# The second feed-forward, its norm and the stores as one unrolled block

## The diff under test

The norm, the feed-forward and the stores become one block, `last_ffn`, in place of three. The batches are written out instead of looped over. Batch 0 is normalised and transposed first; the statistics of batch b + 1 stand in VectorE's order at tile 0 of batch b, its normalisation at tile 1, its transposes in TensorE's order behind gate and up of tile 2, and its two copies in ScalarE's order behind the Silu of tile 2. The transposes of batch 0 go to two banks of Y, those of the others to the gate and up banks that tile 3 writes next. The stores are eight of 256 KB, each issued when two more tiles of x have been added. The title of the change also names a delta rule loop of four heads a body; the diff has no line in the delta rule.

```diff
--- before.py
+++ after.py
@@ -1296,16 +1296,6 @@
                 store(a)
 
 
-def norm_phase(nc, sem, banks, keep, use):
-    with ExitStack() as ctx:
-        v, g, t, s, _ = layer_norm(nc, ctx, sem, use, keep["x"], keep["xnT"], keep["ident"], banks[0:4])
-        block = ctx.enter_context(nc.Block())
-        block.vector(lambda dve: v(dve))
-        block.gpsimd(g)
-        block.tensor(t)
-        block.scalar(s)
-
-
 def ffn(nc, sem, banks, keep, name, wg, wu, wd, inner, sg_scale=None, su_scale=None, beside=None):
 
     x, xnT = keep["x"], keep["xnT"]
@@ -1398,6 +1388,160 @@
                 body(blk, False)
 
 
+
+
+def last_ffn(nc, sem, banks, keep, out):
+
+
+
+
+
+    x, xnT, ident = keep["x"], keep["xnT"], keep["ident"]
+    wg, wu, wd, sg_scale, su_scale = keep["wg2"], keep["wu2"], keep["wd2"], keep["s_gate"], keep["s_up"]
+    tiles, TURN = FF2, 2
+    with ExitStack() as ctx:
+        def sb(n, shape):
+            return ctx.enter_context(nc.sbuf_tensor("lf_" + n, shape, FP32))
+        sg, hid = sb("sg", [P, 2, T]), sb("hid", [P, 2, T])
+        stats, mv = sb("stats", [P, 2, CH, 6]), sb("mv", [P, 2, CH, 2])
+        ve, rstd, half = sb("ve", [P, 2, CH]), sb("rstd", [P, 2, CH]), sb("half", [P, CH])
+        xn = sb("xn", [P, 2, CH, C])
+        GATE, UP, Y = banks[0:2], banks[2:4], banks[4:8]
+        gate_ready, up_ready, silu_done, hid_ready = (sem(f"ff2_{n}") for n in ("gate", "up", "silu", "hid"))
+        down_done, y_ready, y_added, written = sem("ff2_down"), sem("ff2_y"), sem("ff2_y_added"), sem("written")
+        stats_done, var_ready, rstd_ready, xn_ready = sem("lf_stats"), sem("lf_var"), sem("lf_rstd"), sem("lf_xn")
+        turned, stored, const = sem("lf_turned"), sem("lf_stored"), sem("lf_const")
+        block = ctx.enter_context(nc.Block())
+
+        def halves(b):
+
+            return (Y[0], Y[1]) if b == 0 else (GATE[(TURN + 1) % 2], UP[(TURN + 1) % 2])
+
+        @block.tensor
+        def _(pe):
+            def turn(b):
+                pe.wait_ge(xn_ready, b + 1)
+                if b:
+                    pe.wait_ge(silu_done, (b - 1) * tiles + TURN)
+                    pe.wait_ge(hid_ready, (b - 1) * tiles + TURN)
+                for h in range(CK):
+                    for j in range(CH):
+                        last = nc.tensor.transpose(halves(b)[h][:, j * P:(j + 1) * P], xn[:, b % 2, j, h * P:(h + 1) * P], ident[:])
+                last.then_inc(turned, 1)
+
+            def gate_up(b, i):
+                n = b * tiles + i
+                if i == 0:
+                    pe.wait_ge(stored, CK * (b + 1))
+                if i == TURN + 1 and b + 1 < B:
+                    pe.wait_ge(stored, CK * (b + 2))
+                if n >= 2:
+                    pe.wait_ge(silu_done, n - 1)
+                for h in range(CK):
+                    last = nc.tensor.matmul(GATE[i % 2][:], wg[:, h, i * P:(i + 1) * P], xnT[:, h, b * T:(b + 1) * T], start=(h == 0), stop=(h == CK - 1))
+                last.then_inc(gate_ready, 1)
+                if n >= 2:
+                    pe.wait_ge(hid_ready, n - 1)
+                for h in range(CK):
+                    last = nc.tensor.matmul(UP[i % 2][:], wu[:, h, i * P:(i + 1) * P], xnT[:, h, b * T:(b + 1) * T], start=(h == 0), stop=(h == CK - 1))
+                last.then_inc(up_ready, 1)
+
+            def down(b, i):
+                pe.wait_ge(hid_ready, b * tiles + i + 1)
+                if i == 0 and b:
+                    pe.wait_ge(y_added, b * CH)
+                for n in range(CH):
+                    last = nc.tensor.matmul(Y[n][:, 0:C], hid[:, i % 2, n * P:(n + 1) * P], wd[:, i, :], start=(i == 0), stop=(i == tiles - 1))
+                    if i == tiles - 1:
+                        last.then_inc(y_ready, 1)
+                if i < tiles - 1:
+                    last.then_inc(down_done, 1)
+            turn(0)
+            for b in range(B):
+                for i in range(tiles):
+                    gate_up(b, i)
+                    if i == TURN and b + 1 < B:
+                        turn(b + 1)
+                    if i:
+                        down(b, i - 1)
+                down(b, tiles - 1)
+
+        @block.scalar
+        def _(act):
+            def store(b):
+                act.wait_ge(turned, b + 1)
+                for h in range(CK):
+                    nc.scalar.activation(xnT[:, h, b * T:(b + 1) * T], halves(b)[h][:], ACT.Copy).then_inc(stored, 1)
+            store(0)
+            for b in range(B):
+                for i in range(tiles):
+                    n = b * tiles + i
+                    act.wait_ge(gate_ready, n + 1)
+                    if n >= 2:
+                        act.wait_ge(hid_ready, n - 1)
+                    nc.scalar.activation(sg[:, i % 2, :], GATE[i % 2][:], ACT.Silu, scale=sg_scale[:, i:i + 1]).then_inc(silu_done, 1)
+                    if i == TURN and b + 1 < B:
+                        store(b + 1)
+
+        @block.gpsimd
+        def _(pool):
+            nc.gpsimd.memset(half[:], -0.5).then_inc(const, 1)
+            pool.wait_ge(const, 1)
+            for b in range(B):
+                pool.wait_ge(var_ready, b + 1)
+                if b >= 2:
+                    pool.wait_ge(xn_ready, b - 1)
+                nc.gpsimd.tensor_tensor(rstd[:, b % 2, :], ve[:, b % 2, :], half[:], ALU.pow).then_inc(rstd_ready, 1)
+
+        @block.vector
+        def _(dve):
+            def statistics(b):
+                for j in range(CH):
+                    last = nc.vector.bn_stats(stats[:, b % 2, j, :], x[:, (CH * b + j) * C:(CH * b + j + 1) * C])
+                last.then_inc(stats_done, 1)
+                dve.wait_ge(stats_done, 2 * b + 1)
+                for j in range(CH):
+                    last = nc.vector.bn_aggr(mv[:, b % 2, j, :], stats[:, b % 2, j, :])
+                last.then_inc(stats_done, 1)
+                dve.wait_ge(stats_done, 2 * b + 2)
+                nc.vector.tensor_scalar(ve[:, b % 2, :], mv[:, b % 2, :, 1], LN_EPS, None, ALU.add).then_inc(var_ready, 1)
+
+            def normalise(b):
+                dve.wait_ge(rstd_ready, b + 1)
+                if b >= 2:
+                    dve.wait_ge(turned, b - 1)
+                for j in range(CH):
+                    last = nc.vector.tensor_scalar(xn[:, b % 2, j, :], x[:, (CH * b + j) * C:(CH * b + j + 1) * C], mv[:, b % 2, j, 0:1],
+                                                   rstd[:, b % 2, j:j + 1], ALU.subtract, ALU.mult)
+                last.then_inc(xn_ready, 1)
+            statistics(0)
+            normalise(0)
+            for b in range(B):
+                for i in range(tiles):
+                    n = b * tiles + i
+                    if b + 1 < B and i == 0:
+                        statistics(b + 1)
+                    if b + 1 < B and i == 1:
+                        normalise(b + 1)
+                    dve.wait_ge(silu_done, n + 1)
+                    dve.wait_ge(up_ready, n + 1)
+                    if i >= 2:
+                        dve.wait_ge(down_done, b * (tiles - 1) + i - 1)
+                    nc.vector.scalar_tensor_tensor(hid[:, i % 2, :], UP[i % 2][:], su_scale[:, i:i + 1], sg[:, i % 2, :], ALU.mult, ALU.mult).then_inc(hid_ready, 1)
+                for n in range(CH):
+                    dve.wait_ge(y_ready, b * CH + n + 1)
+                    part = x[:, (b * CH + n) * C:(b * CH + n + 1) * C]
+                    nc.vector.tensor_tensor(part, part, Y[n][:, 0:C], ALU.add).then_inc(y_added, 1)
+
+        @block.sync
+        def _(sp):
+            for b in range(B):
+                for half_ in range(2):
+                    n = b * CH + 2 * half_
+                    sp.wait_ge(y_added, n + 2)
+                    sp.dma_start(out[n * P:(n + 2) * P, :].rearrange("(j p) c -> p j c", p=P),
+                                 x[:, n * C:(n + 2) * C].rearrange("p (j c) -> p j c", c=C)).then_inc(written, 16)
+            sp.wait_ge(written, 16 * 2 * B)
 
 
 KVH, GRP, HD = 8, 4, 8
@@ -2004,18 +2148,7 @@
                 ffn(nc, sem, banks, keep, "ff1", keep["wg1"], keep["wu1"], keep["wd1"], SPL_OUT,
                     beside=lambda inside: dequantise(nc, inside, sem, keep, ins))
             attention(nc, sem, banks, keep, ins)
-            norm_phase(nc, sem, banks, keep, 3)
-            ffn(nc, sem, banks, keep, "ff2", keep["wg2"], keep["wu2"], keep["wd2"], FF2 * P, keep["s_gate"], keep["s_up"])
-        x = keep["x"]
-        written = sem("written")
-        block = ctx.enter_context(nc.Block())
-
-        @block.sync
-        def _(sp):
-            for b in range(B):
-                sp.dma_start(out[b * T:(b + 1) * T, :].rearrange("(j p) c -> p j c", p=P),
-                             x[:, CH * b * C:CH * (b + 1) * C].rearrange("p (j c) -> p j c", c=C)).then_inc(written, 16)
-            sp.wait_ge(written, 16 * B)
+            last_ffn(nc, sem, banks, keep, out)
 
 
 def layouts(d):
```

## What the kernel has to compute

```python
x = x + attn0(layernorm(x))        # gated delta rule, 16 key heads, 32 value heads of 128
x = x + ffn0(layernorm(x))         # weights from a spline, 1024 inner channels
x = x + attn1(layernorm(x))        # causal attention, 32 query heads of 8, 8 key heads
x = x + ffn1(layernorm(x))
...
def ffn1(x):                       # 256 -> 704 -> 256, integer weights
    lin = lambda a, wq, s: a @ ((wq.astype(float32) - 128.0) * s[:, None]).T
    return lin(silu(lin(x, wq_gate, s_gate)) * lin(x, wq_up, s_up), wq_down, s_down)
def layernorm(x):                  # over the 256 channels
    return (x - mean(x)) / sqrt(var(x) + 1e-5)
```

## The kernel as it stood

| | before |
|---|---|
| time, median of 3 runs | 3123.46 us (3123.32 to 3126.64) |
| time of the profiled execution | 3109.98 us |
| its span | 3108.2 us |
| TensorE (PE) busy | 2808.2 us (90%) |
| VectorE (DVE) busy | 2166.3 us (70%) |
| ScalarE (ACT) busy | 1421.5 us (46%) |
| GpSimd (POOL) busy | 1752.5 us (56%) |
| share of the chain of waits in L1332, L1338, L1347 | 1%, 1%, 1% |

### Its profile

One profiled execution on the slowest core, in us unless ns is written; L12 is line 12 of the kernel. 1 busy time (PEld: TensorE's weight loads), 2 busy tenths in 40 slices (PEclk: granted clock), 3 DMA queues, 4 the chain that ended last, 5 costly groups with the idle time before them and its releaser, 6 DMA issues. The chain is left out here.

```text
span 3108.2 us, 62003 instructions
## 1 busy us (share of the span) xinstructions
PE 2808.2 (90%) x18884; PEld 1821.2 (59%) x18884; DVE 2166.3 (70%) x5438; ACT 1421.5 (46%) x4087; POOL 1752.5 (56%) x4461
## 2 busy tenths in 40 slices
PE   4569999999999999999999999999879959999988
PEld 3346666666666666666666666666665534444355
DVE  4568888888888887888878888888571147666431
ACT  2335555555555555555555555555351103556611
POOL 1577777777777777777777777777412033330000
PEclk9789999999999999999999999999989978999989
DMA  1112122122122122122121221221020033311000
GB/s 60 43 42 68 43 52 64 42 54 60 49 60 50 49 54 60 49 54 55 44 63 49 50 62 45 57 55 38 17 70 33 0 107 85 86 50 38 2 1 27
DMA packets 265880, 154.39 MB, mean 50 GB/s; under 512 B 219488, under 2 KB 238944, under 8 KB 264672
## 3 DMA queue, kind: packets, MB, share of 16 engines
q1 hardware_dynamic: 264384, 149.60, 18.6%
q10 hardware_dynamic: 1152, 0.69, 0.1%
HBM read 116.52 MB, written 33.29 MB: 48 GB/s over the span
## 5 line engine op out<-in xcount | busy, mean ns | idle before, releaser
L887 POOL TENSOR_TENSOR gd_tmp<-gd_W,gd_dg 128x60 f32<-128x60 f32 (+24 forms) x1984 | 547.9, 276 | 348.6 <-DMA gd_dg<-lt_blocks 197.6
L890 POOL TENSOR_TENSOR gd_W<-gd_W,gd_tmp 128x60 f32<-128x60 f32 (+24 forms) x1984 | 562.6, 284 | 155.7 <-POOL gd_tmp L887 0.2
L480 PE MATMUL bank<-xnT,gd_wvz 128*128 128x512 f32 x1024 | 482.7, 594 | 3.1 <-DVE gd_cvv L927 3.1
L927 DVE SCALAR_TENSOR_TENSOR gd_cvv<-bank,gd_cw,gd_cvv 128x511 f32<-128x511 f32 (+2 forms) x384 | 284.6, 741 | 68.0 <-ACT gd_cvv L732 65.6
L927 DVE SCALAR_TENSOR_TENSOR gd_kq<-bank,gd_cw,gd_kq 128x511 f32<-128x511 f32 (+2 forms) x384 | 287.0, 748 | 19.3 <-ACT gd_kq L727 8.5
L1878 DVE TENSOR_REDUCE at_mx<-bank 128x1 f32<-128x512 f32 (+3 forms) x352 | 208.7, 637 | 81.5 <-PE bank L1654 71.5
L480 PEld LDWEIGHTS bank<-xnT,gd_wvz 128*128 128x128 f32 x1024 | 185.6, 191 | 134.9 <-issue 123.7
L517 PE MATMUL bank<-gd_wo,gd_gated 128*128 128x256 f32 x1040 | 261.1, 385 | 1.7 <-DVE x L1013 0.9
L468 PE MATMUL bank<-xnT,gd_wkq 128*128 128x512 f32 x512 | 232.6, 597 | 13.3 <-DMA gd_wkq<-in_w_kq 8.7
L1753 ACT ACTIVATE at_prob<-bank 128x512 f32<-128x512 f32 x320 | 180.0, 596 | 112.5 <-PE bank L1670 62.4
L798 ACT ACTIVATE gd_qss<-bank,gd_gt 128x128 f32<-128x128 f32 x384 | 119.9, 363 | 236.4 <-PE bank L601 236.4
(11 more groups left out here) (215 smaller groups left out, 6087.7 us busy)
## 6 DMA issues: line engine op xcount, KB each, us to landing
gd_gm<-decay_rows SPq DMA_DIRECT2D x64, 512.0 KB, 3.7
gd_dg<-lt_blocks SPq DMA_DIRECT2D x256, 128.0 KB, 2.6
q_parts<-at_parts SPq DMA_DIRECT2D x24, 384.0 KB, 3.6
at_qp<-q_parts SPq DMA_DIRECT2D x8, 1152.0 KB
gd_wvz<-in_w_vz SPq DMA_DIRECT2D x16, 512.0 KB, 3.6
lt_blocks<-gd_Nt SPq DMA_DIRECT2D x256, 32.0 KB, 1.7
xt_blocks<-gd_W SPq DMA_DIRECT2D x256, 32.0 KB, 2.0
gd_XTa<-xt_blocks SPq DMA_DIRECT2D x256, 32.0 KB, 2.1
```

Source lines behind the costliest of these rows:

```text
L480: last = nc.tensor.matmul(PJ[m % 2][:], wvz[:, c, m * D:(m + 1) * D], xnT[:, c, b * T:(b + 1) * T], start=(c == 0), stop=(c == CK - 1))
L887: nc.gpsimd.tensor_tensor(part, W[:, 0:rows, s:s + 1].broadcast_to((P, rows, cols)), dg[:, s:s + 1, s + 1:].broadcast_to((P, rows, cols)), ...
L890: last = nc.gpsimd.tensor_tensor(W[:, 0:rows, s + 1:], W[:, 0:rows, s + 1:], part, ALU.add)
L927: return nc.vector.scalar_tensor_tensor(dst[:, s:], bank[:, 0:T - s], cw[b][:, n, k:k + 1], dst[:, s:], ALU.mult, ALU.add)
```

## On the chip

The edit hardly moved the run time (-0.37%).

The kernel with the change took 3108.08 us (median of 9 runs). In the same sessions the kernel before took 3117.95 us (median of 9, 3110.34 to 3126.8), not the 3123.46 us of its first three runs. One of the nine runs of the changed kernel was a slow one, at 5626.41 us, and is left out of the ratio. The ratio of the times is 0.9963, with a 95% interval of 0.9949 to 0.9977: 0.37% faster. The two medians alone stand 9.87 us apart, a ratio of 0.9968. The forecast was 3112.7 us, between 3109 and 3119.

The account below looks back on a forecast made before the run. TensorE was taken to bound the feed-forward, with the norm's wait ahead and the stores behind. The terms -8.9 + 2.6 - 4.5 = -10.8 us took 3123.5 to 3112.7 us, range 3109 to 3119.

Parts of the forecast that it names:

- the cold start: First four matmuls of the second feed-forward: expected to stay as slow as before, at 3.75 us.
- The start: From the norm's start to the first gate product: some 8 us in place of 16.84, 8.9 us saved.
- The transposes in TensorE's stream: Three batches of eight transposes enter the feed-forward's gapless stream: about 0.9 us each, 2.6 us added, copies hidden.
- The end: From the start of the stores to the span's end: 3.5 us in place of 8.0, 4.5 us saved.
- Nothing from written-out batches: Second feed-forward's batch loop: it costs TensorE nothing visible, so unrolling it gains nothing.
- the strongest way to a slower kernel: TensorE waiting 1.43 us for written-out code in each of 18 tiles: 25.7 us added, 3138 us; slower given 0.06.

## Review

### Why the mechanism of the prediction held and its time did not

**The main cause of the gain.** The stage from the second feed-forward's norm to the end went from 151.91 to 139.63 us, which is 12.28 us. Two parts make it, and each was shown by taking it away from the changed kernel. With the stores put back behind the last addition, the stage was 144.50 us: the early stores are worth 5.5 us there once the 0.6 us by which the cold start happened to be shorter is left out (the time behind the last addition is 8.07 us against 2.57). With the whole norm put back ahead of the first gate product it was 145.94 us: the overlap is worth 6.3 us. Together that is 11.8 us; the two block boundaries that are gone make up 0.5 us more (0.26 us at the norm, 0.25 at the stores). The measured ratio, 0.9963, is 11.5 us, with an interval of 7.2 to 15.9.

**The start: right.** The prediction took the first gate product to come 8 us after the start of the norm in place of 16.84, when only one batch has to be normalised, transposed and copied, and counted 8.9 us. Measured: 7.82 us, 9.02 us saved. It also held that the cold start would stay, and the first four matmuls took 3.78 us against 3.75.

**The transposes in TensorE's stream: right.** The prediction priced three batches of eight at 2.6 us from weight loads at full clock, with the copies hidden. Measured: 0.87 to 0.88 us a batch, at a granted clock of 1.00, and the stream from the first gate product to the last addition grew from 126.75 to 129.24 us, by 2.49. The rows had a trap here: the norm's own eight transposes took 1.97 us, at a granted clock of 0.50; in the feed-forward, at full clock, the same eight showed 1.04 us. Priced from the cold row, the term would have been 5.9 us.

**The end: right in kind, too small.** The prediction took 8.0 us from the issue of the four stores to the end, put 3.5 us in their place and counted 4.5. Measured from the end of the last addition it is 8.32 us before and 2.57 after, 5.75 saved. Of the 1.25 us that were missed, 0.28 lie between the last addition and the first issue, which the count left out; most of the rest is the size of what remains, 2.57 us where 3.5 were put. The last two stores begin to issue 0.84 us before the last addition ends, and the issue of the second ends 0.40 us behind it; a store of this size lands 2.2 us after its issue (the median of the eight). The Trainium skill (DMA: Bandwidth & Descriptors, "Anatomy of one DMA — SWDGE (gpsimd) path") gives a DMA that GpSimd issues a fixed cost of about 2.0 us, most of it the confirmation of the write, beside the movement of its bytes; for 256 KB an estimate by that page is 2.0 + 262144 / 436000 = 2.6 us. The stores here are issued by SyncE, not by GpSimd, and the profile's 2.2 us decides.

**Nothing from written-out batches: right.** The prediction expected no gain from the missing loop, and named waits for code as the strongest way to a slower kernel (1.43 us at each of 18 tiles). Neither a gain nor such waits came: with the batches alone written out in the kernel before, the stage was 151.69 us against 151.91 and the kernel 1.0007 of the one before (0.9992 to 1.0022).

**The step that failed: the level from which the sum was taken, and the width of the range.** The prediction took 10.8 us off 3123.46 us, the median of three runs that lay within 3.3 us, and set the lower end only 3.7 us below its forecast of 3112.7. The upper part was meant for gaps and shifts of other blocks, the lower part for nothing. But the kernel before shows no such fixed level: over nine runs its median was 3117.95 us, over 29 others in a session on chip 0 3110.36, over 17 in another on chip 7 3115.24, with single runs from 3099.85 to 3126.8. The level and the width decided it, and not the sum. The only term of the sum that was clearly mis-sized is the end, with 4.5 us where 5.75 were measured; but even the whole measured saving of the stage, 12.28 us, taken off 3123.46 gives 3111.2 us, inside the stated range. Set beside 3117.95 the forecast of 10.8 us would have given 3107.2 against 3108.08 measured; that 10.8 lies nearer to the 11.5 us of the ratio than to the 12.28 us of the stage is chance. The times before gave a warning: the profiled execution took 3109.98 us, 13.5 us less than the median beside it.

**Where the scatter sits.** Not in the part that changed. In two traces of the kernel before the stage was 151.91 and 151.88 us, but the norm started at 2956.29 and 2960.82. In two traces of the kernel before with the early stores alone the stage was 146.19 and 146.21 us, but the norm started at 2953.21 and 2961.99. Of that 8.8 us, 7.9 arose between the first and the last matmul of one line of the delta rule (2100.3 and 2108.2 us), with the same instructions in one and the same kernel, though on two chips. Over eight traces of six kernels the norm started between 2945.6 and 2964.1 us.

The chip alone does not explain it: on chip 0 four traces of four kernels put the norm between 2945.6 and 2964.1 us, and single runs of the kernel before took 3099.85 to 3118.01 us. The traces point to one companion. Between those two matmuls of the delta rule, GpSimd was busy for 1564.6 to 1564.8 us in four of the eight traces, where the stretch took 2099.6 to 2105.3 us, and for 1571.1 to 1571.8 us in the other four, where it took 2104.8 to 2109.3. Whether this makes the stretch longer or only goes with it was not settled: no run took it apart.

Nor is it shown that the changed kernel has no offset of its own ahead of the norm. Against a large one stand the ratios. The savings of the stage alone would give 0.9961 for the changed kernel, 0.9976 with its stores late, 0.9981 with its norm ahead and 0.9999 for the batches written out alone; measured were 0.9963, 0.9974, 0.9969 and 1.0007, each with that value inside its interval. For one stands that the norm started at 2961.2 to 2964.1 us in all three traces of kernels with the single last block, and at 2945.6 to 2962.0 in the five others. The interval of the changed kernel's ratio leaves some 4 us either way.

### What to carry to other kernels

- Where two kernels differ in one stage, compare that stage in both traces, start to end: here it agreed to 0.03 us in two pairs of executions of one kernel, while the start of the stage moved by up to 18 us over all traces. Only the stage could tell the 5.7 us of the early stores from the 6.3 us of the overlap. Compare its parts too: where the half clock ended sooner at its start, as in the kernel with late stores, the stage was 0.6 us shorter for that alone.
- A forecast of a time needs the scatter of the level as well as the error of the sum. Three runs close together do not show it, and a profiled execution far from their median is a sign that it is wide.
- In front of and behind a stream that one engine fills without a gap, look for work that waits for all batches when the first or last would do. Move it inside, and price it there at the clock of the stream, not at that of the place where it stands now.

### What the runs showed of the hardware that was not expected

- Two sessions, on chips 0 and 7, gave the kernel before with early stores alone ratios of 0.9959 (0.9946 to 0.9971) and 0.9979 (0.9967 to 0.9992) to the same kernel before, with the changed stage equal to 0.02 us. The eight runs of the first, 3096.37 to 3101.34 us, lay close together while the kernel before scattered from 3099.85 to 3118.01 us in the same session: a narrow spread did not mean a right ratio.
- In the delta rule GpSimd's busy time took one of two values, 1564.6 to 1564.8 us or 1571.1 to 1571.8 us, for the same 4233 instructions; on chip 0 both occurred.
- Eight transposes of 128 x 128 float32 showed 1.97 us at a granted clock of 0.50 and 1.04 us at 1.00, so they do follow the clock; in the kernel before, behind the norm's 32 transposes it was still at 0.50.
